# First layer's attention on one core: output products of a pair of tiles issued ahead of the next pair's value products

### What is the reference?

```python
def _L0_attn_ref(query, w_q, b_q, w_k, b_k, w_v, b_v, w_o, b_o):
    B, T, D_MODEL = (1, 1024, 256)
    NUM_HEADS, HEAD_SIZE = (16, 128)
    q = (query @ w_q + b_q).reshape(B, T, NUM_HEADS, HEAD_SIZE)
    k = (query @ w_k + b_k).reshape(B, T, NUM_HEADS, HEAD_SIZE)
    v = (query @ w_v + b_v).reshape(B, T, NUM_HEADS, HEAD_SIZE)
    logits = jnp.einsum('bthd,bThd->bhtT', q, k) * jax.lax.rsqrt(jnp.float32(HEAD_SIZE))
    ...
    logits = logits - 10000000000.0 * (1.0 - mask)
    weights = jax.nn.softmax(logits, axis=-1)
    attn = jnp.einsum('bhtT,bThd->bthd', weights, v).reshape(B, T, NUM_HEADS * HEAD_SIZE)
    return attn @ w_o + b_o
...
h = _layernorm(x, axis=-1) * (1 + ca) + sa
x = x + ga * _L0_attn_ref(h, ...)
```

### What does the change do?

In TensorE's list, at even steps, the output products of pair (u - 4) / 2 are issued ahead of the first half of the value products of pair u / 2 - 1, where they stood behind it.

```diff
--- before.py
+++ after.py
@@ -564,12 +564,12 @@
                     constants(range(6 + 5 * u, 11 + 5 * u))
                 if u < STEPS:
                     turn(u)
+                if u >= 4 and u % 2 == 0:
+                    out(u, (u - 4) // 2)
                 if u >= 2 and u % 2 == 0 and u // 2 - 1 < DUOS:
                     values(u // 2 - 1, 0)
                 if u >= 3 and u % 2 == 1 and (u - 3) // 2 < DUOS:
                     values((u - 3) // 2, 1)
-                if u >= 4 and u % 2 == 0:
-                    out(u, (u - 4) // 2)
                 if u in group_at:
                     group(u, group_at[u])
             pe.wait_ge(turned_kept, before[STEPS])
```

### What did one profiled run look like?

The page is one execution under the profiler, slowest core; times in us unless marked ns, Lnnn a source line. Parts: engine busy times, 40 slices in busy tenths (PEclk is TensorE's granted clock), DMA queues, the critical chain, the costliest instruction groups (busy, mean ns, idle before and its releaser), DMA issues. The chain is left out here.

```text
span 1669.7 us, 23908 instructions
## 1 busy us (share of the span) xinstructions
PE 1416.7 (85%) x8052; PEld 1127.5 (68%) x8052; DVE 1035.0 (62%) x2275; ACT 674.6 (40%) x1614; POOL 261.8 (16%) x406
## 2 busy tenths in 40 slices
PE   5999999999997659059999999998988999898026
PEld 4899899899986348026777777776866566685014
DVE  3677776767775601448868788785244488532884
ACT  3666665656653112024444444442132355422401
POOL 2211011101101431731111111111001000000120
PEclk8999999999997857569999999999989999899557
DMA  4000000000003127120000000002010200000000
GB/s 186 14 14 20 13 14 14 14 14 13 2 21 127 53 79 247 42 69 7 29 1 22 7 11 12 1 1 95 0 57 1 86 1 1 14 1 26 0 0 26
DMA packets 18235, 56.54 MB, mean 34 GB/s; under 512 B 4058, under 2 KB 7978, under 8 KB 16976
## 3 DMA queue, kind: packets, MB, share of 16 engines
q1 hardware_dynamic: 11984, 47.96, 8.4%
q0 software_dynamic: 3840, 5.14, 1.0%
q10 hardware_dynamic: 2304, 2.10, 0.4%
HBM read 51.10 MB, written 9.44 MB: 36 GB/s over the span
## 5 line engine op out<-in xcount | busy, mean ns | idle before, releaser
L530 PE MATMUL acc<-pt,v 128*128 128x256 f32 (+1 forms) x960 | 141.7, 289 | 1.8 <-DVE att L789 1.8
L1681 ACT ACTIVATE arena<-acc,nmax 128x256 f32<-128x256 f32 (+7 forms) x128 | 94.2, 739 | 109.1 <-DVE nmax L1800 108.7
L181 ACT ACTIVATE ht<-acc,modc 128x128 f32<-128x128 f32 x128 | 49.3, 454 | 217.2 <-PE acc L171 216.5
L1583 PE MATMUL acc<-v,xn 128*128 128x256 f32 x576 | 134.9, 379 | 0.3 <-ACT o L1688 0.3
L500 PE MATMUL acc<-k,q 128*128 128x512 f32 (+3 forms) x576 | 124.6, 343 | 0.0
L530 PEld LDWEIGHTS acc<-pt,v 128*128 128x128 f32 x960 | 122.7, 191 | 2.1 <-DVE att L789 2.1
L1583 PEld LDWEIGHTS acc<-v,xn 128*128 128x128 f32 x576 | 108.2, 190 | 15.8 <-ACT o L1688 0.5
L647 ACT ACTIVATE pt<-acc 128x512 fp32r<-128x512 f32 (+1 forms) x192 | 87.2, 489 | 72.4 <-PE acc L513 70.4
L1553 PE MATMUL acc<-k,wmod 128*128 128x512 f32 (+3 forms) x288 | 109.1, 500 | 4.5 <-ACT arena L1681 2.6
L1800 DVE TENSOR_REDUCE nmax<-acc 128x1 f32<-128x256 f32 (+7 forms) x128 | 94.6, 753 | 28.9 <-PE acc L1554 22.6
L635 ACT ACTIVATE ht<-acc,nmax 128x128 f32<-128x128 f32 (+7 forms) x128 | 95.1, 743 | 38.3 <-DVE nmax L767 35.6
(11 more groups left out here) (352 smaller groups left out, 3003.9 us busy)
## 6 DMA issues: line engine op xcount, KB each, us to landing
wexp<-in_l_wexp SPq DMA_DIRECT2D x16, 768.0 KB, 6.3
wmod<-in_wmod SPq DMA_DIRECT2D x4, 1536.0 KB, 7.5
early<-in_l_wqk SPq DMA_DIRECT2D x14, 257.0 KB, 2.7
arena<-in_arena SPq DMA_DIRECT2D x1, 3072.0 KB, 12.3
arena<-in_arena SPq DMA_DIRECT2D x1, 2310.0 KB, 9.2
arena<-in_l_wo SPq DMA_DIRECT2D x1, 2048.0 KB, 14.2
slots_in<-zero SPq DMA_DIRECT2D x4, 512.0 KB, 13.7
rows<-slots_in ACTq DMA_DIRECT2D x16, 128.0 KB, 2.3
```

The source lines that it names most:

```text
L530: last = pe.matmul(V[:, at:], v[h % 3][mv][:, j, :], pt[d % 2][mp][:, j, at:], start=(j + mv + mp == 0), stop=(mv == 1 and j == 2 * a + 1))
L1583: last = pe.matmul(O, mixed_t[:, t % 2, j, :], v[:, j, :], start=(j == 0), stop=(j == n - 1))
L1681: act.activation(ex[:, s % 2, m, 0:n], S[m][:, 0:n], ACT.Exp, bias=nmax[:, s % 2, m:m + 1], accum_out=rsum[:, s % 2, m:m + 1]).then_inc(ex ...
```

### How fast was the old version?

| what | value |
|---|---|
| median of 3 | 1675.23 us |
| lowest, highest | 1670.39, 1676.79 us |
| profiled execution, its own time | 1671.28 us |
| its span | 1669.7 us |
| TensorE matmul, busy over the span | 1416.7 us (85%) |
| VectorE, ScalarE, GpSimd busy | 1035.0, 674.6, 261.8 us |

### What did the forecast say?

In the first layer's attention TensorE's own instruction order was taken as the critical path. The sum 18 + 2.6 - 0.9, about 20 us on 1675, gave 1695 us, 8 times in 10 between 1685 and 1702.

### Faster or slower?

Run time went up by 1.3%.

| | before | after |
|---|---|---|
| median | 1672.95 us (4 runs) | 1694.84 us (4 runs) |
| lowest, highest | 1670.39, 1676.79 us | 1694.37, 1697.43 us |
| profiled execution, its own time | 1671.28 us | 1697.43 us |
| its span | 1669.7 us | 1695.8 us |

The ratio is 1.0132, with a 95% interval from 1.0106 to 1.0158: the change made the kernel slower by 22 us. Beside 1674.82 us, the median of the 25 runs of the kernel before that the experiments are compared with, it is 20 us. The profiled execution of after is the longest of its four.

The account below looks back on a forecast made before the run.

Parts of the forecast that it names:

- The wait at step 0: Step 0 of a head: TensorE waits about 1.2 us for bank W behind the V group, 15 times, 18 us.
- The wait at step 4: Step 4 of a head: the output products wait 0.17 us for bank W, 15 times, 2.6 us.
- No cost at steps 2 and 6: Step 6: bank W is free at 273.70 us, before 274.21 us; step 2 follows no group in W: nothing.
- The strongest way to not slower: Pieces waiting in VectorE come sooner, the V group's subtraction finds both engines free: near 1674 us; chance within 0.5% 0.09.
- What was given back: Last pair's end: VectorE's earlier addition could shorten it by at most one set of output products, 0.88 us.

### Why was the prediction right, and where its terms were off?

**Where the kernel is bound.** The prediction held that in the first layer's attention TensorE's own instruction order is the critical path. The traces bear it out. Each of the 16 heads is worked off in 8 steps, and after the change TensorE's weight loads (PEld in the timeline) stood still for 1.25 us at step 0 of a head and for 0.25 to 0.29 us at step 4; the period of a head, 29.37 us before, grew by 1.62 us.

**The main cause.** The loss is TensorE standing still ahead of the output products, until VectorE has read the projection group that lies in the same bank of PSUM (the memory that the products are written to), bank W. At step 0 of a head a V group, a projection of values, has just been issued, and only a short score product and one transpose lie between it and the output products; before the change 12 value products lay there too and covered the subtraction. With the order changed at step 0 alone the kernel was slower by a ratio of 1.0109 (1.0066 to 1.0152), with 15 waits of 16.3 us in all and a head of 30.69 us. With the full change and that V group moved to another bank, the ratio was 1.0001 (0.9975 to 1.0028), and a head took 29.67 us and not 30.99. That independent matmul groups should rotate through different PSUM banks, so that reading one overlaps the next group's products, is what the Trainium skill, "Perfetto Trace Analysis", section "Matmuls", advises; the trace of the kernel with the moved group agrees, as its output products load 1.2 us before the subtraction of the group ends.

**Why the ready work did not step in.** The value products waited for nothing, and yet they came after the wait: their weight loads began at 262.80 us, behind the output products' at 262.10 us, as the list has them. The Trainium skill, "PSUM — Partial Sum Buffer", section "Engine vs sequencer instructions", says that matmuls start and complete in program order; the trace agrees for the starts, 262.13 us for the output products and 262.92 us for the value products.

**The wait at step 0, predicted at 15 x 1.2 = 18 us.** The prediction took the end of the V group's subtraction, less the start of the value products, whose place the output products take. The number of places was right, the size was 1.32 us, 19.8 us in all. Two small things were left out: the start that counts is that of the weight load, 250.87 us in the trace before and not the matmul's 250.90, and between the end of the subtraction and the start of the released weight load lie 0.11 us, which is read from the trace after. With both, the times of the kernel before give 251.33 + 0.75 + 0.11 - 250.87 = 1.32 us, which is what was measured. The prediction also placed the start of the output products at 252.41 us behind the end of the value products; by its own rows that end is 250.90 + 1.68 = 252.58 us, a modelled end, and the sum does not use it.

**The wait at step 4, predicted at 15 x 0.17 = 2.6 us.** The subtraction here is that of a Q group in every second head and of a K group in the others; the prediction took the one head that it had read, a Q head, for all 15. It was 0.32 us in that head and 0.29 us on average, by the period with the order changed at step 4 alone, 4.4 us in all. The same two terms were missing: 265.90 + 0.75 + 0.12 - 266.45 = 0.32 us. In the whole kernel's time this alone could not be told from none (ratio 1.0002, 0.9980 to 1.0024).

**No cost at steps 2 and 6.** Right: with the order changed there and at the last pair but one the period was 29.37 us as before, the ratio 0.9987 (0.9965 to 1.0008). The sentence that a group has just used bank W at every second even step is wrong, as it is three in four, steps 0, 4 and 6; the prediction's own sum goes through all three.

**The strongest way to not slower.** It was that additions in VectorE no longer hold up its other work, so that the subtraction comes sooner. One half did happen: waits of VectorE's addition for the output products fell from 16.4 us (32 times) to 9.0 us (17 times) after the change, and to 0.8 us with the group moved. By the view of the line of the output products, in the kernel after and in that with the moved group:

```profile
  DVE x L800: 9.0, 17
```

```profile
  DVE x L800: 0.8, 2
```

It bought nothing at step 0, as the subtraction there follows the V group's own end, which lies on TensorE: it starts 1.01 us after the weight loads of the step's scores in both kernels (250.32 and 251.33 us, 260.22 and 261.23 us).

**What was given back, predicted at 0.9 us.** In the two profiled executions the stage, from the first projection to the last set of output products, took 487.2 us before and 508.6 us after: 21.4 us more, where 15 heads make 24.3. The missing 2.9 us lie at its ends, and most of them are TensorE's clock and not the order. At the start, where the order is the same in all kernels, the first projections to the first V group took 8.13 us before, 7.20 us after and 6.90 to 7.19 us in the four other profiles. The clock rose later in the kernel before than in these four: from 35 to 37 us it was 0.50 before and 0.79 to 0.92 in them. The busy time by stretch, before and with the order changed at steps 2 and 6 (the granted clock is the first of the three numbers at the end), shows:

```profile
35.00:37.00 2.00, 2.00 (x6) 1.61 (x5) 1.88 (x2) 0.13 (x2) 0.00 (x0) 0.50 0.03 8
```

```profile
35.00:37.00 2.00, 2.00 (x9) 1.62 (x8) 1.81 (x2) 0.76 (x2) 0.00 (x0) 0.89 0.03 8
```

For the kernel after, the same view gives 1.00 from 30 us on, and its matmuls contradict this: the first 12 projection products took 4.96 us, 5.46 us before, where at a granted clock of 1.00 6 of them take 1.55 us. So its clock too was low at first, and its row can't be used there. At the end, the timeline of TensorE (L530 is the value products, L542 the output products) and two stretches of busy time of the kernel before show:

```profile
508.44 1.24 PE L530 MATMUL acc<-pt,v 128*128 128x256 f32 x9
511.43 2.42 PE L530 MATMUL acc<-pt,v 128*128 128x256 f32 x12 [1.75 <-DVE att L789]
...
514.93 1.77 PE L530 MATMUL acc<-pt,v 128*128 128x256 f32 x12
517.91 0.98 PE L542 MATMUL acc<-wo_part,att 128*128 128x256 f32 x6 [1.21 <-DVE att L789]
```

```profile
512.00:514.00 2.00, 2.00 (x12) 2.00 (x11) 0.09 (x2) 0.00 (x0) 0.00 (x0) 0.52 0.01 4
514.00:516.00 2.00, 2.00 (x13) 2.00 (x12) 0.83 (x3) 0.00 (x0) 0.00 (x0) 0.63 0.00 0
```

The last fence is the busy time by stretch, whose granted clock was 0.52 and 0.63 there, so that TensorE ran partly at 1.2 and partly at 2.4 GHz, right behind a wait of 1.75 us. The same end in the kernel with the order changed at step 4 alone, which has the old order here and a full clock throughout:

```profile
512.00 1.24 PE L530 MATMUL acc<-pt,v 128*128 128x256 f32 x9
515.00 1.70 PE L530 MATMUL acc<-pt,v 128*128 128x256 f32 x12 [1.76 <-DVE att L792]
...
517.25 1.53 PE L530 MATMUL acc<-pt,v 128*128 128x256 f32 x12
520.19 0.98 PE L542 MATMUL acc<-wo_part,att 128*128 128x256 f32 x6 [1.41 <-DVE att L792]
```

and after the change, also at a full clock:

```profile
532.60 1.25 PE L530 MATMUL acc<-pt,v 128*128 128x256 f32 x9
535.42 0.98 PE L542 MATMUL acc<-wo_part,att 128*128 128x256 f32 x6 [1.58 <-DVE att L789]
536.24 2.97 PE L530 MATMUL acc<-pt,v 128*128 128x256 f32 x24
540.14 0.99 PE L542 MATMUL acc<-wo_part,att 128*128 128x256 f32 x6 [0.93 <-DVE att L789]
```

From the second half of the value products of the last pair but one to the last set of output products it is 9.47 us before, 8.19 us in the old order at full clock, and 7.54 us after. So the order itself gave back 0.65 us at the end, where the prediction had named 0.9 as the most that it could and had put this most into its sum (it is 7.53 us in both other kernels with the new order there), and 1.28 us were the dip in the clock. A comparison without either clock effect agrees: with the new order at steps 2 and 6 and at the end, the stage took 484.2 us, and 508.6 us after the full change, 24.4 us more, where 15 x 1.62 is 24.3. Whether the order also changes how often the clock dips stays open: it dipped in two of three profiles in the old order and in none of three in the new one.

**The sum.** 19.8 + 4.4 - 0.65 is 23.6 us; the medians say 21.9 us, and the interval, 17.7 to 26.4 us of 1672.95, holds both. The forecast of 20 us had each wait too small, by 0.12 us a head. The forecast time of 1695 us lies within 0.2 us of the measured 1694.84, and that is luck: the prediction started from 1675 us, 2 us above the median before of 1672.95, and added 2 us less than the medians differ by. The error of its sum, 3.6 us, is far below the 15 us by which single executions of the kernel before differ.

**The rest of the kernel.** The profiled execution was longer by 26.1 us. Nearly all of the 4.7 us beyond the stage's 21.4 are 0.8 us ahead of it, 2.0 us in the experts' stage (218.6 us before and 220.6 us after, from the first gate product to the first score of the second layer) and 1.7 us between the second layer's attention and its feed-forward part (76.7 and 78.4 us), where no instruction is changed. Neither of the last two can be put down to the change: the experts' stage took 212.6 to 229.0 us in the six profiles, and the other stretch 78.3 to 78.4 us in all but that of the kernel before. The profiled execution is the longest of the four; the other three took 1694.37 to 1695.12 us.

### What carries over to other kernels?

Where an engine is busy throughout, as TensorE was here, a piece that moves up costs time if its buffers are not free at its new place: list the waits of the piece that moves up, and for each the instruction that releases it. A wait that was hidden shows in no view of waits before the change: it has to be computed, from the end of the releasing instruction plus the release's own delay, less the start of the weight load at the new place. Here it gives 1.32 us at step 0 and 0.32 us at step 4. Where the order must change, give the piece another bank than the one just written; here that, done for the V group, took back 1.32 of the 1.62 us a head, and no loss was left that the total time could show. Measure such a change by the period of a repeated piece, and read every kind of head: here two kinds take turns, with waits of 0.27 and 0.32 us at step 4.

### What did the runs show of the hardware?

- From the end of a VectorE subtraction to the start of the TensorE weight load that it released it took 0.11 us (261.99 to 262.10 us) and 0.12 us (277.87 to 277.99 us); it is 0.11 to 0.12 us in each of the 30 places after the change.
- Fifteen gaps of 1.25 us in TensorE's work did not lower its clock: it was granted 1.00 from 40 to 520 us, where a gap lies in each head of 31 us, as from 40 to 505 us before the change without them.
- TensorE's granted clock dipped to 0.52 from 512 to 514 us behind a wait of 1.75 us in the kernel before, and did not behind one of 1.76 us with the order changed at step 4 alone.
- From the output products of step 0 to those of the next head it took the same time within 0.05 us over 14 heads in each of the six profiles, while whole executions of the kernel before differed by 15 us (1662.51 to 1677.76 us in 25 runs). A cost of 0.29 us a head is plain in the period and couldn't be seen in the total.
